# The order of layer-norm statistics and normalization on VectorE, ahead of a convolution and attention kernel

### What is the reference?

```python
xn = _layernorm(x, axis=-1)                 # mean, variance over 4096 columns
s = _L0_attn_ref(xn, ...)                   # conv (3 taps, 4096 -> 3072), q/k/v
                                            # projections, causal attention in blocks
                                            # of 128 rows, output and final projection
g = _silu(_L0_ffn_ref(xn, ...))             # router: logits = xn @ router_weight.T (64),
                                            # softmax, top 8, xn*w_sum + w_dense @ expert_bias
x = x + s * g
```

### Which lines change?

In the loop over tiles, VectorE's statistics of tile j are emitted at the head of iteration j. Before, the statistics of tile 0 stood ahead of the loop, and in iteration j those of tile j+1 stood ahead of the reciprocal and the normalization of tile j. The order on the other engines, the buffers and the semaphores stay as they are.

```diff
-        @DV
-        def _(e):
-            emit_stats(e, 0)
-
         for j in range(NTILE + 1):
             halo = (j == NTILE)
             xt = xslots[j % 2]
             rows = slice(0, 16) if halo else slice(0, 128)
             jc = 8 if halo else j
 
+            @DV
+            def _(e, j=j):
+                emit_stats(e, j)
+
             @AC
             def _(e, j=j, rows=rows, jc=jc):
                 e.wait_ge(cAG.h, j + 1)
...
             @DV
             def _(e, j=j, rows=rows, jc=jc):
-                if j + 1 <= NTILE:
-                    emit_stats(e, j + 1)
                 e.wait_ge(cSQ.h, j + 1)
                 dedge(e, e.reciprocal(t_r[rows, jc:jc + 1], t_sc1[rows, :]))
```

### What does the profiler show before the change?

How to read it: one execution, slowest core, us unless ns; L and a number is a source line. 1 busy time by engine, 2 the same in 40 slices (tenths; PEclk the granted TensorE clock), 3 DMA queues, 4 the chain that set the end, 5 groups by cost and what they waited for, 6 DMA issues and landing times.

```text
span 1956.0 us, 18861 instructions; the slowest of 8 cores (1930.9 to 1956.0 us)
## 1 busy us (share of the span) xinstructions
PE 1563.1 (80%) x7874; PEld 762.4 (39%) x7996; DVE 392.9 (20%) x644; ACT 383.6 (20%) x453; POOL 229.3 (12%) x180
## 2 busy tenths in 40 slices
PE   3233479999999999999999999989467657777672
PEld 3233354444444444444444444434244434222120
DVE  2455520000000000000000000000532550264564
ACT  1333300000000000000000000088533442332322
POOL 0000011111111111111111111000000000133243
PEclk8666679999999999999999999999555555787776
DMA  5766656666666666666666666644100017324424
GB/s 135 167 145 159 136 66 76 76 76 76 75 76 76 76 76 75 76 76 76 76 75 77 76 77 76 95 66 64 44 1 1 1 22 139 66 86 132 126 86 172
DMA packets 230825, 163.68 MB, mean 84 GB/s; under 512 B 74691, under 2 KB 222403, under 8 KB 226499
## 3 DMA queue, kind: packets, MB, share of 16 engines
q0 software_dynamic: 155472, 92.97, 37.5%
q1 hardware_dynamic: 75270, 69.50, 13.2%
HBM read 220.69 MB, written 16.78 MB: 121 GB/s over the span
## 4 chain that ended last, share of the span: by engine, by line
PE 55%; DMA 13%; DVE 9%; ACT 6%; another core or an unknown queue 4%; SPq 4%; POOL 4%; issue 3%; POOLq 0%; DVEq 0%; ACTq 0%
PE pCv L652 51%; DMA AL<-x 9%; DMA AL<-pw 4%; POOL AL L1069 2%; ACT AL L714 2%; DVE tStat L326 2%; POOL AL L1072 2%; SPq L439 2%; SPq L434 2%; DVE AL L807 1%; PE pQ L736 1%; DVE tRs L799 1%; ACT L714 1%; DVE tSc L785 1%
## 5 line engine op out<-in xcount | busy, mean ns | idle before, releaser
L652 PE MATMUL pCv<-AL 128*128 128x512 bf16 x4515 | 995.5, 379 | 5.0
L652 PEld LDWEIGHTS pCv<-AL 128*128 128x128 bf16 x4608 | 449.6, 98 | 550.6
L785 DVE TENSOR_REDUCE tSc<-pS 128x1 f32<-128x512 f32 x32 | 21.8, 680 | 1190.5 <-PE pS L778 1104.1
L595 POOL DMA_DIRECT2D AL<-cw x144 | 125.9, 875 | 1118.6 <-PE pCv L652 863.7
L667 ACT ACTIVATE AL<-pCv,tCbT 128x512 bf16<-128x512 f32 x48 | 29.0, 687 | 889.2 <-PE pCv L652 889.2
L472 PE MATMUL pLgT<-AL 128*64 128x128 bf16 x768 | 61.4, 261 | 150.5 <-DMA AL<-AL 150.5
L1001 PE MATMUL pPr<-AL 128*128 128x512 bf16 x436 | 121.8, 424 | 21.3 <-DVE AL L1049 20.4
L472 PEld LDWEIGHTS pLgT<-AL 128*64 128x64 bf16 x768 | 60.3, 140 | 151.6 <-issue 151.6
L933 PE MATMUL pWO<-AL 64*128 64x256 bf16 x512 | 109.8, 415 | 5.7 <-DVE AL L859 5.7
L933 PEld LDWEIGHTS pWO<-AL 64*128 64x128 bf16 x512 | 73.3, 144 | 41.3 <-issue 6.6
L1001 PEld LDWEIGHTS pPr<-AL 128*128 128x128 bf16 x448 | 42.5, 105 | 95.7 <-issue 63.1
(11 more groups left out here) (97 smaller groups left out, 906.0 us busy)
## 6 DMA issues: line engine op xcount, KB each, us to landing
AL<-cw POOLq DMA_DIRECT2D x144, 512.0 KB, 5.9
AL<-x SPq DMA_DIRECT2D x16, 2048.0 KB, 15.3
out<-AL SPq DMA_DIRECT2D x8, 2048.0 KB, 9.2
AL<-pw POOLq DMA_DIRECT2D x8, 1024.0 KB, 8.7
AL<-wq POOLq DMA_DIRECT2D x1, 2048.0 KB, 19.9
AL<-wk POOLq DMA_DIRECT2D x1, 2048.0 KB, 16.9
AL<-wv POOLq DMA_DIRECT2D x1, 2048.0 KB, 18.1
AL<-wo POOLq DMA_DIRECT2D x1, 2048.0 KB, 18.7
```

Source lines behind the costliest of these rows:

```text
L595: sCWs[gi % 4].add(e.dma_start(out=cwr[:, gi % 4, :].rearrange("p (g f) -> p g f", g=8), in_=d_cw[s, g].rearrange("g p f -> p g f")), 16)
L652: ins = e.matmul(p_cv[:, 512 * (bs + 2 * sub + hf): 512 * (bs + 2 * sub + hf) + 512], lhsT, xnTh[:, o:o + 512], start=(step == 0), stop=(s ...
L785: cNM.add(e.reduce_max(nmax[Q % 2][:], p_S[:, 512 * (Q % 2):512 * (Q % 2) + 512], axis=AX.X, negate=True), 1)
```

### How fast was the old version?

| what | value |
|---|---|
| time, median of 2 runs | 1950.21 us (1939.04 to 1961.39) |
| time of the profiled execution | 1957.54 us |
| its span, slowest core (core 6) | 1956.0 us |
| spans of the 8 cores | 1930.9 to 1956.0 us |
| TensorE busy | 1563.1 us (80%) |
| VectorE busy | 392.9 us (20%) |
| ScalarE busy | 383.6 us (20%) |
| first convolution matmul in the chain that ended last | 273.86 us |
| convolution matmuls, busy | 995.5 us |

### What was predicted before the run?

The prediction took a ring of one tile at a time, with one large load in flight, to bound the kernel until the convolution. Saving 48 us over seven periods and 2 us at tile 0 gave 1950 to 1900 us; forecast 1901, range 1880 to 1924.

### Did it help?

New time over old: 0.967, so faster.

| | before | after |
|---|---|---|
| time, median of the runs | 1952.56 us (10 runs, a disturbed one among them) | 1889.46 us (11 runs) |
| time, mean of the undisturbed runs | 1949.6 us (9 runs) | 1885.7 us (11 runs) |
| ratio, undisturbed runs | | 0.967, 95% interval 0.963 to 0.972 |
| span of the profiled execution, slowest core | 1956.0 us | 1887.4 us |
| start of the convolution, mean of the 8 cores' traces | 271.8 us | 205.2 us |

What follows compares the result with a forecast made beforehand.

Steps and rivals of the forecast that it cites:

- the ring: First stage before the change: one tile at a time, only one large load in flight, 26.1 us a tile.
- already in SBUF: First stage after the change: tile j+1 is loaded and its statistics run under tile j's transposes; no separate size.
- nothing behind the stage changes: From the convolution on, the kernel stays as it was; the convolution simply starts about 50 us earlier.
- the new period: Time per tile in the first stage after the change: 17.4 to 20.5 us of DMA work, taken as 19.2 us.
- I take 19.2 us: seven periods save 7 x 6.9 = 48 us: First stage: each of seven tile periods falls from 26.1 to 19.2 us, saving 48 us.
- perfect packing of the DMA work: First stage after the change: transposes and load fit together fully on the DMA engines, 17.4 us a tile.
- tile 0: Start of the first stage: no wait for tile 1's 4.86 us of statistics, but the square root is paid; 2 us saved.
- the square root's trip: VectorE to ScalarE and back, now on each tile's path in the first stage: by estimate 2 to 3 us.
- The way to no gain: First stage: transposes and loads slow each other, period near 24 us, only 16 us saved, 1934 us; within 2%: 0.25.

### Why was the prediction right, and where its sum was off?

**The main cause.** Before the change, the normalization of tile j waited for the load of tile j+1 and for that tile's statistics, and the load of tile j+2 was issued only behind tile j's transposes. So the load (8.2 us in the tile whose chain was shown), 5.2 us of statistics, the normalization and the transposes stood in one row, 26.2 us a tile, with the DMA engines idle (busy tenths of 0) during the statistics. The change let tile j be normalized on its own statistics. The period fell to 15.35 us for the first two tiles and 17.2 us for the next four, and the convolution started at 205.2 us instead of 271.8 us. The kernel became 63.9 us faster. With the new order but the wait for the next tile's load put back, it started at 235.2 us, and the kernel took 1912.25 us: of the 66.6 us, 36.6 come from the statistics off the chain, and the other 30.0 from the load off it.

**Right: the ring and what bounds it.** The prediction said that only one large load is ever in flight before, and that after the change the DMA work of transposes and load bounds a tile, with VectorE's loop below it. With half the statistics, the changed kernel's convolution start moved by 0.7 us and the freed time became waiting for loads. With half the load in tiles 2 to 7 the period fell from 17.2 to 15.34 us and no statistics of these tiles waited for a load. The same cut of the statistics in the kernel before moved the start by 17.6 us. One clause did not hold: tile j+1 was to be "already in SBUF" while the transposes of tile j ran. For tile 4 that failed on seven of the 8 cores, and the later tiles' statistics waited up to 4.3 us for their loads, as they do where the DMA work sets the pace.

**Right: nothing behind the stage changes.** From tile 7's normalization to the convolution it took 43.3 us before and after. The time behind the convolution's start on the slowest core was 1682.1 and 1679.5 us. Mean spans moved by more than the stage did (1948.5 to 1872.9 us, or 75.6 against 66.6). The stretch behind the start was 1677 us as a mean before and 1668 us after, and between 1661 and 1668 us in the other four kernels that were run. The traces put this difference in the last loop, over the 8 output tiles. On a core with a short rest a tile takes about 32 us there, and on one with a long rest about 35 us; after the change, x took 11.8 us from issue to landing on core 0 and 14.8 us on core 6 (medians of four loads). It comes on neighbouring cores together: the rest is about 1680 us or more on cores 2 to 7 before, on 6 and 7 after the change, and on no core with half the statistics in either kernel. So it does not go with the order of the statistics. What makes those loads slower was not shown.

**Mis-sized: the new period.** The step that failed in size is "I take 19.2 us: seven periods save 7 x 6.9 = 48 us". It was a middle between perfect packing of the DMA work (17.4 us, from a DMA share of 0.67 of 26 us) and transposes and load strictly one behind the other (20.5 us). The traces show packing at the good end, 17.2 us as a mean of the cores. That it lies even below the 17.4 us shows that this bound was not a firm one: counted in the same way, the DMA work after the change was 1.06 of 17.6 us, or 18.7 us a tile, more than the period. The first two periods were not bound by DMA at all: the loads of tiles 0 and 1 are both issued at the start, so tile 1 was there when it was wanted, and tile 2 came before VectorE got to it (no statistics of either waited on any core); 15.35 us is VectorE's loop, 12.9 us of work and the trip to ScalarE. The prediction had VectorE's loop below the bound for all seven. The seven periods took 116.5 us (161.8 - 45.3) instead of the forecast 7 x 19.2 = 134.4. Against it stands a smaller error: the last period before was 20.5 us and not 26.1, because the ninth tile's load is 32 KB (3.18 us in the chain instead of 8.17), and the others were a little longer than 26.1, so the seven took 178.8 us and not 182.7. Net, 62.3 us came from the periods where 48 were forecast.

**Mis-sized: tile 0.** Forecast 2 us, measured 4.4 us (49.7 to 45.3). Only the 4.86 us of statistics had been counted as gone; the aggregate (0.37 us) and the wait for tile 1's load (0.9 us as a mean of the cores) went with them, and the square root's trip cost less than the 2 to 3 us estimated: 1.77 us from the aggregate's end to the reciprocal, 1.28 of it a table load. Together 4.86 + 0.37 + 0.9 - 1.77 = 4.4 us. The sum is 62.3 + 4.4 = 66.7 us; the convolution start moved 66.6 us and the mean time 63.9. The forecast of 1901 us came within 16 us of the measured 1885.7 although both terms were too small: 50 us in place of 66.7.

The Trainium skill (ScalarE: Activation LUTs, What ACT_TABLE_LOAD costs) gives 1283 ns for a table load, with which the trace agrees (1.28 us), and a further 1380 ns of drain at every switch between table sets. The trace shows no such drain: the load starts 0.08 us behind the aggregate and the whole trip is 1.77 us. By the Trainium skill's 2.66 us the trip would be at least 2.95 us with the 0.29 us square root, and VectorE's loop, as an estimate, 15.3 + 1.2 = 16.5 us; the measured loop is 15.3 us.

**The way to no gain did not come about.** It was that transposes and loads slow each other on the DMA engines down to 24 us a tile. They do meet: SyncE took 10.20 us to issue two transposes where it took 4.42 us before, with a load queued ahead of them. But the two together took 17.2 us a tile, where 12.4 us of transposes and 8.2 us of load one behind the other would have taken 20.6.

### What carries over to other kernels?

Two buffers do not make two transfers overlap: look at what the issue of the next load hangs on. The Trainium skill (Trainium Kernel Development and Optimization, Best Practices) says to double-buffer so that DMA and compute overlap; this kernel had two buffers before the change as well, and its DMA share was still 0.67, because an in-order engine asked for tile j+1 before it finished tile j, and only tile j's end could issue the load of j+2. When such a wait goes, size the new period as the largest of the parts that now run beside each other, with the work on one resource counted together (here 12.4 us of transposes and 8.2 us of load on the DMA engines, 20.6 us in series and 17.2 as measured, against VectorE's loop of 15.3), and count the first tiles, whose data is already there, and the last, whose load is small, by themselves.

### What did the runs show that was not expected?

- The DMA share does not tell whether the DMA engines set the period. It was 1.06 with the period bound by DMA (17.2 us) and 1.08 with half the loads, where VectorE's loop bound it (15.34 us) and no statistics waited for a load:

```profile
78.43:139.76 61.33, 37.48 (x511) 36.54 (x510) 51.32 (x68) 30.43 (x28) 0.00 (x0) 0.81 1.08 206
```

  This row is from the windows of the kernel with half the loads, in the columns shown above. VectorE's waits for loads tell the two apart, and the share does not. The rate (206 GB/s against 238) cannot be compared as it stands, because the transfers are another mix: the transposes are the same, and the load is half. Nor were the DMA engines far from setting the period there: by estimate 12.4 us of transposes and half of 8.2 us of load are 16.5 us in series.

- SyncE is held while transfers queue. Its timeline after the change (start us, us, engine, line):

```profile
114.28 10.20 SPq L432 DMA_TRANSPOSE AL<-AL  x2
124.57 5.41 SPq L437 DMA_TRANSPOSE AL<-AL  x2
130.57 0.34 SPq L449 DMA_DIRECT2D AL<-x  x1
131.01 11.61 SPq L432 DMA_TRANSPOSE AL<-AL  x2
```

  and before it:

```profile
159.23 4.42 SPq L434 DMA_TRANSPOSE AL<-AL  x2
```

  Two transposes behind a load that was just issued take 10.20 and 11.61 us to issue, against 4.42 us before. With four transposes and one load a tile, SyncE is then busy nearly all of the time: from 114.28 to 130.57 it issues one tile's work without a pause longer than 0.6 us. With half loads, and as many issues, two transposes take 5.2 to 5.7 us, so the time follows what is queued. Whether issuing from a second engine would have helped was not tried.
